# Scores in batches of four, two and two units, V placed by VectorE between them

## The chip, the cores and the metric

One Trainium2 chip, eight cores, each with its own 128 query rows; no core waits for another. The metric is the device time of the slowest core in microseconds, the median over several runs.

## What is computed

A cross-attention layer and an expert feed-forward layer, fp32, for 4 batches of 256 rows with 128 features:

```python
Q, K, V = heads(layernorm(x) @ w_q.T), heads(ctx @ w_k.T), heads(ctx @ w_v.T)   # 16 heads of 8
scores = where(mask == 0, -1e9, Q @ K.T / sqrt(8))                              # 256 keys
x1 = x + softmax(scores) @ V @ w_o.T + b_o
x2 = layernorm(x1)
y = x1 + experts(x2, top 8 of 32, from 2 of 4 groups) + shared_mlp(x2)
```

Each core takes one batch's 256 keys and half of its queries.

## The kernel before

Everything is laid out once per core, without loops over tiles; each engine's list of instructions is written by hand in the order in which it runs, and semaphores join the engines. What sets the order around the change is these five lists alone.

The 16 heads form 8 units of two heads. Per unit: TensorE writes the mask into a bank (`mask_bias`, L259, one 512-column bf16 product), adds the scores of both heads (`batch_scores`, L272; four units at a time, each in one row group of 32 rows, two heads, two passes each for fp32, 16 records in all), VectorE takes the negated row maxima of the unit (`row_max`, L549), ScalarE makes the two exponentials with their row sums (`exponentials`, L466, an ACTIVATE and the reading of its accumulator), TensorE turns the 128x256 probabilities of each head (`turn`, L286), VectorE or ScalarE copies the turned unit to SBUF (`turned_copy`, L555 and L475; `last_copy`, L566 and L473), and TensorE multiplies with V (`sum_values`, L314) into one bank `o_ps`.

V is projected (L346) and placed (`place_values`, L485) in a wide zeroed tile. The reciprocals of the row sums (L571) are widened to 128 columns (L575), turned (`turn_sums`, L353), copied (L501), and multiply the summed values (L603, which gives `oT`). From there the chain goes on: projection (L384, L386; L379 and L382 add the residual), statistics, router on VectorE, and the experts' products (L403, L411, L429) on TensorE.

The accumulation memory has 8 banks: `s_ps` five (scores of unit u in bank u mod 5), `t_ps` two (turned unit u in bank u mod 2), `o_ps` one. `m_ps` is the last bank of `s_ps`. V's projection lies in `o_ps`; K, the turned x and Q in `t_ps`.

The order before. TensorE: masks 0 to 4, scores of units 0 to 3, V's projection, turn 0, mask 5, turn 1, masks 6 and 7, scores of units 4 to 7, turns 2, 3 and 4, value products 0 to 3, turns 5, 6 and the first head of 7, value products 4 and 5, the last head of 7, the turned sums, value products 6 and 7. ScalarE: exponentials of units 0 to 3, copy 1, placement of V, exponentials 4 to 7, copy 6, half of copy 7, copy of the turned sums. VectorE: maxima 0 to 3, statistics of x, copy 0, their aggregation, maxima 4 and 5, copy 2, maximum 6, copy 3, maximum 7, copies 4 and 5, statistics of the output weights, reciprocal, their aggregation, widening, half of copy 7. GpSimd centres x (L243) and the output weights (L246) once their aggregations are there.

The waits which the change touches are `copied(u)` (the copy that frees a turned bank or lets the value products go), `p_ready` (counts exponentials), `v_ready` (V placed), `last_turned` and `turned`.

Of the kernel before, what the change touches and what calls it, by code (L numbers as in the profile page):

```python
# [27 lines left out]
GH = 4  # L28
# [5 lines left out]
ACT_UNITS = (1, 6, 7)  # L34
# [29 lines left out]
def build(nc, x, kpack, qpack, vpack, rows, mask, wgT, wuT, wdT, out):  # L64
    with ExitStack() as ctx:
# [41 lines left out]
        z, zinv1, zinv = sb("z", [P, H]), sb("zinv1", [P, H]), sb("zinv", [P, GH, H // GH, DK])  # L107
# [59 lines left out]
        def copied(u):  # L167

            by_act = sum(x <= u for x in ACT_UNITS)
            return (pT_act, by_act) if u in ACT_UNITS else (pT_dve, u + 1 - by_act)  # L170

        k_place, v_place = t_ps[:, 0, 0:S], o_ps[:, 0:KC * P]
# [17 lines left out]
        def t_bank(u):  # L190
            return t_ps[:, u % T_RING, :]

        def s_bank(u):

            return s_ps[:, u % S_RING, :]
# [5 lines left out]
        def t_place(u, i):  # L201

            if u == UNITS - 1 and i == 0:
                return s_bank(UNITS - BATCH + 1)[:, 0:KC * P].rearrange("k (c q) -> k c q", c=KC)
            return t_bank(u).rearrange("k (c i q) -> k c i q", c=KC, i=UH)[:, :, i, :]
# [51 lines left out]
        def _(pe):  # L257
# [4 lines left out]
            def batch_scores(b):  # L262
# [6 lines left out]
                for i in range(UH):  # L269
                    for j in range(BATCH):  # L270
# [6 lines left out]
            def masked(u):  # L277

                if u >= S_RING:
                    pe.wait_ge(p_ready, UH * (u - S_RING + 1))  # L280
                mask_bias(s_bank(u), UH)

            def turn_head(u, i):
                pe.wait_ge(p_ready, UH * u + i + 1)
# [4 lines left out]
            def turn(u):  # L289

                if u >= T_RING:
                    pe.wait_ge(*copied(u - T_RING))
# [3 lines left out]
            def turn_last(i):  # L296
                if i == 0:
                    turn_head(UNITS - 1, 0).then_inc(last_turned, 1)
                else:
                    pe.wait_ge(*copied(UNITS - 1 - T_RING))  # L300
                    turn_head(UNITS - 1, 1).then_inc(turned, 1)

            def sum_values(u):
                pe.wait_ge(*copied(u))
                if u == UNITS - 1:
                    pe.wait_ge(pT_dve, UNITS - len(ACT_UNITS) + 1)
                if u == 0:

                    pe.wait_ge(v_ready, KC)
# [30 lines left out]
            for u in range(S_RING):  # L340
                masked(u)
            batch_scores(0)

            pe.wait_ge(d_v, 16)
            for c in range(KC):
# [3 lines left out]

            def turn_sums():  # L350

                pe.wait_ge(zinv_ready, 1)
                nc.tensor.transpose(m_ps[:, 0:P], zinv[:, :, :, :].rearrange("q r s d -> q (r s d)"),  # L353
                                    ident).then_inc(zT_ps, 1)

            turn(0)
# [372 lines left out]
```

## Time and profile before

| | |
|---|---|
| Runs shown | 41.08, 41.14, 41.18 us; median 41.14 |
| The profiled execution | 40.95 us |
| Its span on the slowest core (core 5) | 39.2 us; all cores 38.0 to 39.2 |
| PE busy | 33.1 us (85%) |
| DVE busy | 21.5 us (55%) |
| ACT busy | 17.0 us (43%) |
| POOL busy | 6.5 us (16%) |

The span is what the profiler sees from the first to the last instruction of a core; the device time also holds what lies around it. PE is TensorE's products, DVE VectorE, ACT ScalarE, POOL GpSimd. A busy share is an average over stages with different limits, so the stage that the change touches (8 to 23 us) is read by itself. In a timeline row stand the start, the duration, the engine, the line of the kernel, the operation, the tile written and the tile read, the shapes, how many instructions are merged into the row, and in brackets the idle time ahead of it and what ended that. Recorded durations overlap: the next instruction of an engine often starts before the one before it is shown as ended, so the cost in a queue is the distance between starts.

### The profile page before, as it was taken

The page shows a single profiled execution, that of the slowest core. Times are in us where ns is not written, and L with a number is a line of the kernel's source. Part 1 is how long each engine was busy: PE and PEld are TensorE (multiplying, and loading weights), DVE is VectorE, ACT ScalarE, POOL GpSimd, SP SyncE. Part 2 cuts the span into 40 slices and gives each one's busy share as a digit, 9 for nine tenths or more (in the row PEclk, how much of TensorE's full clock was granted, in tenths as well). Part 3 has the DMA queues.
Part 4 walks back from the last instruction along what each step waited for, and adds up shares of the span by engine and source line. Part 5 has one row for each costly group of instructions (what it writes and reads, how often), then busy time and mean ns, then how long its engine had stood idle before and what let it go on. Part 6 is the DMA issues. An engine that isn't in the chain of part 4 may idle for free.

```text
span 39.2 us, 748 instructions; the slowest of 8 cores (38.0 to 39.2 us)
## 1 busy us (share of the span) xinstructions
PE 33.1 (85%) x273; PEld 23.6 (60%) x273; DVE 21.5 (55%) x67; ACT 17.0 (43%) x53; POOL 6.5 (16%) x15
## 2 busy tenths in 40 slices
PE   2999999699929979829999996999999979999600
PEld 1333233445605346528767784999999959999400
DVE  0004240270499902999989026258886789797200
ACT  0860003000069999499875504196625664100000
POOL 4800500904000060000004100500000009400000
PEclk9999999999999999999999999999999999999999
DMA  0169779999999899610000000000100000000010
GB/s 0 16 235 262 41 132 219 230 338 338 364 347 347 302 356 347 267 44 0 17 0 0 0 0 0 0 0 0 25 0 0 0 0 0 0 8 0 0 41 26
DMA packets 1444, 4.21 MB, mean 108 GB/s; under 512 B 160, under 2 KB 1056, under 8 KB 1056
## 3 DMA queue, kind: packets, MB, share of 16 engines
q1 hardware_dynamic: 1296, 3.97, 34.6%
q10 hardware_dynamic: 144, 0.20, 1.4%
q8 instruction: 2, 0.03, 0.4%
q14 instruction: 2, 0.02, 0.1%
HBM read 4.10 MB, written 0.07 MB: 106 GB/s over the span
## 4 chain that ended last, share of the span: by engine, by line
PE 74%; ACT 9%; DVE 8%; issue 1%
PE s_ps L325 13%; PE o_ps L429 10%; PE s_ps L411 9%; PE t_ps L403 9%; PE o_ps L314 7%; ACT prob L466 7%; PE t_ps L286 6%; PE s_ps L272 5%; DVE minus_top L549 5%; PE s_ps L259 4%; PE t_ps L330 3%; DVE probT L555 2%; ACT gate L518 2%; PE t_ps L336 1%; PE s_ps L379 1%
## 5 line engine op out<-in xcount | busy, mean ns | idle before, releaser
L466 ACT ACTIVATE prob<-s_ps,minus_top 128x256 f32<-128x256 f32 x16 | 7.3, 480 | 5.4 <-DVE minus_top L549 5.3
L549 DVE TENSOR_REDUCE minus_top<-s_ps 128x2 f32<-128x512 f32 x8 | 5.1, 684 | 3.3 <-PE s_ps L272 3.3
L286 PE MATMUL t_ps<-q_in,prob 128*128 128x128 f32 x30 | 5.2, 288 | 1.7 <-DVE probT L555 0.9
L325 PE MATMUL s_ps<-const-bfloat16-1.0 128*32 128x512 bf16 x13 | 5.0, 553 | 0.8 <-PEq L721 0.8
L286 PEld LDWEIGHTS t_ps<-q_in,prob 128*128 128x128 f32 x30 | 3.1, 141 | 3.7 <-ACT prob L466 1.6
L403 PE MATMUL t_ps<-x2T,wg_sb 128*128 128x128 f32 x34 | 4.5, 278 | 0.2 <-ACT gate L518 0.2
L403 PEld LDWEIGHTS t_ps<-x2T,wg_sb 128*128 128x128 f32 x34 | 4.1, 192 | 0.4 <-ACT gate L518 0.4
L429 PE MATMUL o_ps<-wd_sb,hid 128*128 128x128 f32 x34 | 4.0, 275 | 0.0
L411 PE MATMUL s_ps<-x1cT,wu_sb 128*128 128x128 f32 x32 | 3.9, 278 | 0.0
L429 PEld LDWEIGHTS o_ps<-wd_sb,hid 128*128 128x128 f32 x34 | 3.9, 192 | 0.0
L518 ACT ACTIVATE gate<-t_ps 128x512 f32<-128x512 f32 (+2 forms) x6 | 2.7, 472 | 2.6 <-PE t_ps L403 2.6
L411 PEld LDWEIGHTS s_ps<-x1cT,wu_sb 128*128 128x128 f32 x32 | 3.7, 192 | 0.0
L325 PEld LDWEIGHTS s_ps<-const-bfloat16-1.0 128*32 128x32 bf16 x13 | 1.5, 127 | 3.6 <-issue 3.3
L555 DVE COPY probT<-t_ps 128x512 f32<-128x512 f32 x5 | 3.4, 682 | 0.1
L466 ACT ACTIVATION_READ_ACCUMULATOR prob<-s_ps,minus_top 128x1 f32 x16 | 3.4, 212 | 0.0
L619 DVE TENSOR_TENSOR hid<-gw_sb,s_ps 128x512 f32<-128x512 f32 (+1 forms) x5 | 2.8, 579 | 0.4 <-POOL gw_sb L254 0.3
L314 PE MATMUL o_ps<-probT,v_wide 128*32 128x128 f32 x64 | 3.0, 278 | 0.0
L259 PE MATMUL s_ps<-bias,identb 128*128 128x512 bf16 x8 | 2.4, 379 | 0.3 <-ACT prob L466 0.3
L627 DVE TENSOR_TENSOR gw_sb<-s_ps,gate 128x512 f32<-128x512 f32 (+1 forms) x4 | 2.2, 554 | 0.6 <-ACT gate L518 0.6
L254 POOL TENSOR_TENSOR gw_sb<-gate,up_sb 128x512 f32<-128x512 f32 x1 | 1.3, 1276 | 7.4 <-ACT gate L518 7.4
L314 PEld LDWEIGHTS o_ps<-probT,v_wide 128*32 128x32 f32 x64 | 2.1, 109 | 0.6 <-issue 0.3
L272 PE MATMUL s_ps<-kT,q_placed 32*128 32x256 f32 x32 | 2.3, 400 | 0.0
(98 smaller groups left out, 34.8 us busy)
## 6 DMA issues: line engine op xcount, KB each, us to landing
wg_sb<-in_wgT SPq DMA_DIRECT2D x1, 1088.0 KB, 8.6
wu_sb<-in_wuT SPq DMA_DIRECT2D x1, 1088.0 KB, 11.5
wd_sb<-in_wdT SPq DMA_DIRECT2D x1, 1088.0 KB, 14.0
k_in<-in_kpack ACTq DMA_DIRECT2D x1, 192.0 KB, 2.9
v_in<-in_vpack SPq DMA_DIRECT2D x1, 144.0 KB, 5.1
q_in<-in_qpack SPq DMA_DIRECT2D x1, 130.0 KB, 2.8
mask_sb<-in_mask SPq DMA_DIRECT2D x1, 128.0 KB, 5.1
row_sb<-in_rows SPq DMA_DIRECT2D x1, 80.0 KB, 6.3
```

What stands on the lines that cost most here:

```text
L259: nc.tensor.matmul(place, identb[:, :], bias[:, :].unsqueeze(1).broadcast_to([P, heads, S]), start=True, stop=False, skip_group_check=True)
L272: last = nc.tensor.matmul(s_place(BATCH * b + j, i), q_placed[rows_of, UH * b + i, :], kT[rows_of, :], start=False, stop=True, skip_group_ ...
L286: last = nc.tensor.transpose(t_place(u, i)[:, c, :], prob[:, u, i, c * P:(c + 1) * P], ident)
L314: last = nc.tensor.matmul(o_ps[ROWS * r:ROWS * (r + 1), 0:P], v_wide[:, c, slot * P + ROWS * r:slot * P + ROWS * (r + 1)], probT[:, u, c, ...
L325: nc.tensor.matmul(bank[0:ROWS, :], ones[:, 0:ROWS], ones, start=True, stop=True, skip_group_check=True)
L403: last = nc.tensor.matmul(g_place(k)[:, i * P:(i + 1) * P], wg_sb[:, (first + i) * P:(first + i + 1) * P], x2T[:, :], start=True, stop=True)
L411: last = nc.tensor.matmul(u_place(k)[:, i * P:(i + 1) * P], wu_sb[:, (first + i) * P:(first + i + 1) * P], (x1cT if k else x2T)[:, :], sta ...
L429: last = nc.tensor.matmul(o_ps[:, 0:D], hid[:, k, i * P:(i + 1) * P], wd_sb[:, first + i, :], start=(k == 0), stop=(k == NFG - 1 and i == ...
L466: nc.scalar.activation(prob[:, u, i, :], s_place(u, i), ACT.Exp, bias=minus_top[:, h:h + 1], accum_out=z[:, h:h + 1]).then_inc(p_ready, 1)
L518: nc.scalar.activation(gate[:, k, 0:count * P], g_place(k), ACT.Silu).then_inc(gate_ready, 1)
L549: nc.vector.tensor_reduce(minus_top[:, UH * u:UH * (u + 1)], s_bank(u).rearrange("q (i k) -> q i k", k=S), AX.X, ALU.max, negate=True).the ...
L555: nc.vector.tensor_copy(probT[:, u, :, :].rearrange("k c q -> k (c q)"), t_bank(u)).then_inc(pT_dve, 1)
```

## The change

The scores come in three batches: units 0 to 3, then 4 and 5 (`groups` 0 and 1 of the second batch), then 6 and 7. Unit 5 has its scores in `o_ps`, units 6 and 7 in banks 0 and 1 of `s_ps`. Units 2, 3 and 4 are turned onto their own score banks (`OWN_BANK`) once both of their exponentials are done; the two heads of unit 7 into banks 2 and 3 of `s_ps`. V is projected into the second half of `t_ps` bank 1, after both parts of the placed queries are there, and VectorE places it, between maxima 3 and 4. ScalarE has all exponentials in one stretch, then copies 4 and 6; the other copies are VectorE's. The sums are kept in the order in which they are turned, and turned into bank 0 of `s_ps` ahead of the value products of units 2 to 7. The statistics of x and of the output weights stand on VectorE behind copy 2, their aggregations behind copy 3. The wait for the copied sums ahead of L379 goes.

```diff
@@ -31,7 +31,8 @@
 S_RING, T_RING = 5, 2
-ACT_UNITS = (1, 6, 7)
+OWN_BANK = (2, 3, 4)
+DVE_COPIES, ACT_COPIES = (0, 1, 2, 3, 5), (4, 6)
 ROWS = P // GH
@@ -104,7 +105,7 @@
         probT = sb("probT", [P, UNITS, KC, UH * P])
-        z, zinv1, zinv = sb("z", [P, H]), sb("zinv1", [P, H]), sb("zinv", [P, GH, H // GH, DK])
+        z, zinv, zinv_wide = sb("z", [P, GH, NGRP]), sb("zinv", [P, H]), sb("zinv_wide", [P, H, DK])
         zT, oT = sb("zT", [P, P]), sb("oT", [P, P])
@@ -166,10 +167,12 @@
-            by_act = sum(x <= u for x in ACT_UNITS)
-            return (pT_act, by_act) if u in ACT_UNITS else (pT_dve, u + 1 - by_act)
-        k_place, v_place = t_ps[:, 0, 0:S], o_ps[:, 0:KC * P]
+            if u in ACT_COPIES:
+                return pT_act, ACT_COPIES.index(u) + 1
+            return pT_dve, len(DVE_COPIES) + UH if u == UNITS - 1 else DVE_COPIES.index(u) + 1
+        k_place, v_place = t_ps[:, 0, 0:S], t_ps[:, 1, 2 * P:(2 + KC) * P]
+        zT_place = s_ps[:, 0, 0:P]
         xnT_place, q_place = t_ps[:, 1, 0:P], t_ps[:, 1, P:2 * P]
@@ -188,11 +191,11 @@
         def t_bank(u):
-            return t_ps[:, u % T_RING, :]
+            return s_ps[:, u, :] if u in OWN_BANK else t_ps[:, u % (T_RING + 3), :]
...
-            return s_ps[:, u % S_RING, :]
+            return o_ps[:, :] if u == S_RING else s_ps[:, u % (S_RING + 1), :]
@@ -200,8 +203,8 @@
-            if u == UNITS - 1 and i == 0:
-                return s_bank(UNITS - BATCH + 1)[:, 0:KC * P].rearrange("k (c q) -> k c q", c=KC)
+            if u == UNITS - 1:
+                return s_ps[:, T_RING + i, 0:KC * P].rearrange("k (c q) -> k c q", c=KC)
             return t_bank(u).rearrange("k (c i q) -> k c i q", c=KC, i=UH)[:, :, i, :]
@@ -259,7 +262,7 @@
-            def batch_scores(b):
+            def batch_scores(b, groups):
@@ -267,7 +270,7 @@
                 for i in range(UH):
-                    for j in range(BATCH):
+                    for j in groups:
                         rows_of = slice(ROWS * j, ROWS * (j + 1))
@@ -276,37 +279,36 @@
-                if u >= S_RING:
-                    pe.wait_ge(p_ready, UH * (u - S_RING + 1))
+                if u > S_RING:
+                    pe.wait_ge(p_ready, UH * (u - S_RING))
                 mask_bias(s_bank(u), UH)
...
             def turn_head(u, i):
-                pe.wait_ge(p_ready, UH * u + i + 1)
+                pe.wait_ge(p_ready, UH * u + (UH if u in OWN_BANK else i + 1))
                 for c in range(KC):
...
-                if u >= T_RING:
-                    pe.wait_ge(*copied(u - T_RING))
+                if u == 1:
+                    pe.wait_ge(v_ready, KC)
+                if u >= T_RING + len(OWN_BANK):
+                    pe.wait_ge(*copied(u - T_RING - len(OWN_BANK)))
                 turn_head(u, 0)
...
-            def turn_last(i):
-                if i == 0:
-                    turn_head(UNITS - 1, 0).then_inc(last_turned, 1)
-                else:
-                    pe.wait_ge(*copied(UNITS - 1 - T_RING))
-                    turn_head(UNITS - 1, 1).then_inc(turned, 1)
+            def turn_last():
+                pe.wait_ge(*copied(T_RING))
+                turn_head(UNITS - 1, 0).then_inc(last_turned, 1)
+                pe.wait_ge(*copied(T_RING + 1))
+                turn_head(UNITS - 1, 1).then_inc(turned, 1)
...
                 pe.wait_ge(*copied(u))
-                if u == UNITS - 1:
-                    pe.wait_ge(pT_dve, UNITS - len(ACT_UNITS) + 1)
                 if u == 0:
...
-                    pe.wait_ge(v_ready, KC)
+                    pe.wait_ge(p_ready, UH * (S_RING + 1))
                 for c in range(KC):
@@ -337,45 +339,42 @@
             pe.wait_ge(bias_ready, 1)
-            for u in range(S_RING):
+            for u in range(BATCH):
                 masked(u)
-            batch_scores(0)
+            batch_scores(0, range(BATCH))
...
             pe.wait_ge(d_v, 16)
+            pe.wait_ge(q_placed_ready, UH)
             for c in range(KC):
...
+            masked(4)
+            masked(5)
+            batch_scores(1, (0, 1))
+            turn(0)
+            masked(6)
+            turn(1)
+            masked(7)
+            batch_scores(1, (2, 3))
+            for u in range(2, 6):
+                turn(u)
             def turn_sums():
...
                 pe.wait_ge(zinv_ready, 1)
-                nc.tensor.transpose(m_ps[:, 0:P], zinv[:, :, :, :].rearrange("q r s d -> q (r s d)"),
-                                    ident).then_inc(zT_ps, 1)
-            turn(0)
-            masked(5)
-            turn(1)
-            masked(6)
-            masked(7)
-            batch_scores(1)
-            turn(2)
-            turn(3)
-            turn(4)
-            for u in range(BATCH):
+                nc.tensor.transpose(zT_place, zinv_wide[:, :, :].rearrange("q h d -> q (h d)"), ident).then_inc(zT_ps, 1)
+            sum_values(0)
+            sum_values(1)
+            turn(6)
+            turn_last()
+            turn_sums()
+            for u in range(2, UNITS):
                 sum_values(u)
-            turn(5)
-            turn(6)
-            turn_last(0)
-            sum_values(4)
-            sum_values(5)
-            turn_last(1)
-            turn_sums()
-            sum_values(6)
-            sum_values(7)
...
             pe.wait_ge(xb_ready, 1)
-            pe.wait_ge(zT_ready, 1)
             nc.tensor.matmul(m_ps[:, 0:D], ident, xb[:, :], start=True, stop=False)
@@ -463,42 +462,22 @@
                     h = UH * u + i
+                    slot, r = divmod(h, GH)
                     nc.scalar.activation(prob[:, u, i, :], s_place(u, i),
                                          ACT.Exp, bias=minus_top[:, h:h + 1],
-                                         accum_out=z[:, h:h + 1]).then_inc(p_ready, 1)
+                                         accum_out=z[:, r, slot:slot + 1]).then_inc(p_ready, 1)
...
                 act.wait_ge(turned, u + 1)
-                if u == UNITS - 1:
-                    nc.scalar.activation(probT[:, u, :, P:2 * P], t_place(u, 1), ACT.Copy).then_inc(pT_act, 1)
-                    return
                 nc.scalar.activation(probT[:, u, :, :].rearrange("k c q -> k (c q)"), t_bank(u),
...
-            def place_values():
-                act.wait_ge(v_ps, 1)
-                act.wait_ge(pool_set, 1)
-                for c in range(KC):
-                    placed = v_wide[:, c, :].rearrange("p (s w) -> p s w", s=NGRP)[:, :, 0:P].rearrange(
-                        "p s (r w) -> p s r w", r=GH)[:, :, :, 0:DK]
-                    nc.scalar.activation(placed, v_place[:, c * P:(c + 1) * P].rearrange("p (s r d) -> p s r d", s=NGRP, d=DK),
-                                         ACT.Copy).then_inc(v_ready, 1)
-            exponentials(0)
-            exponentials(1)
-            exponentials(2)
-            exponentials(3)
-            turned_copy(1)
-            place_values()
-            exponentials(4)
-            exponentials(5)
-            exponentials(6)
-            exponentials(7)
+            for u in range(UNITS):
+                exponentials(u)
+            turned_copy(4)
             turned_copy(6)
-            turned_copy(7)
             act.wait_ge(zT_ps, 1)
-            nc.scalar.activation(zT[:, :], m_ps[:, 0:P], ACT.Copy).then_inc(zT_ready, 1)
+            nc.scalar.activation(zT[:, :], zT_place, ACT.Copy).then_inc(zT_ready, 1)
@@ -560,43 +539,53 @@
-            def last_copy():
+            def place_values():
+                dve.wait_ge(v_ps, 1)
+                dve.wait_ge(pool_set, 1)
+                for c in range(KC):
+                    placed = v_wide[:, c, :].rearrange("p (s w) -> p s w", s=NGRP)[:, :, 0:P].rearrange(
+                        "p s (r w) -> p s r w", r=GH)[:, :, :, 0:DK]
+                    nc.vector.tensor_copy(placed, v_place[:, c * P:(c + 1) * P].rearrange(
+                        "p (s r d) -> p s r d", s=NGRP, d=DK)).then_inc(v_ready, 1)
+            def last_copy(i):
                 u = UNITS - 1
-                dve.wait_ge(last_turned, 1)
-                nc.vector.tensor_copy(probT[:, u, :, 0:P], t_place(u, 0)).then_inc(pT_dve, 1)
+                if i == 0:
+                    dve.wait_ge(last_turned, 1)
+                else:
+                    dve.wait_ge(turned, UNITS)
+                nc.vector.tensor_copy(probT[:, u, :, i * P:(i + 1) * P], t_place(u, i)).then_inc(pT_dve, 1)
...
                 dve.wait_ge(p_ready, H)
-                ready = nc.vector.reciprocal(zinv1[:, :], z[:, :])
-                dve.wait_ge(wo_stats_ready, 1)
-                nc.vector.bn_aggr(wo_mean_var[:, :], wo_stats[:, :]).then_inc(wo_mean_ready, 1)
-                link(ready)
-                nc.vector.tensor_copy(zinv[:, :, :, :],
-                                      zinv1[:, :].rearrange("q (s r) -> q r s", r=GH).unsqueeze(3).broadcast_to(
-                                          [P, GH, H // GH, DK])).then_inc(zinv_ready, 1)
-            row_max(0)
-            row_max(1)
-            row_max(2)
-            row_max(3)
+                link(nc.vector.reciprocal(zinv[:, :], z[:, :, :].rearrange("q r s -> q (r s)")))
+                nc.vector.tensor_copy(zinv_wide[:, :, :], zinv[:, :].unsqueeze(2).broadcast_to([P, H, DK])).then_inc(zinv_ready, 1)
+            for u in range(BATCH):
+                row_max(u)
+            place_values()
+            row_max(4)
+            turned_copy(0)
+            row_max(5)
+            turned_copy(1)
+            row_max(6)
+            row_max(7)
+            turned_copy(2)
             dve.wait_ge(xb_ready, 1)
             nc.vector.bn_stats(xb_stats[:, :], xb[:, :]).then_inc(xb_stats_ready, 1)
-            turned_copy(0)
+            nc.vector.bn_stats(wo_stats[:, :], wo).then_inc(wo_stats_ready, 1)
+            turned_copy(3)
             dve.wait_ge(xb_stats_ready, 1)
             nc.vector.bn_aggr(xb_mean_var[:, :], xb_stats[:, :]).then_inc(xb_mean_ready, 1)
-            row_max(4)
-            row_max(5)
-            turned_copy(2)
-            row_max(6)
-            turned_copy(3)
-            row_max(7)
-            turned_copy(4)
+            dve.wait_ge(wo_stats_ready, 1)
+            nc.vector.bn_aggr(wo_mean_var[:, :], wo_stats[:, :]).then_inc(wo_mean_ready, 1)
+            over_sums()
             turned_copy(5)
-            nc.vector.bn_stats(wo_stats[:, :], wo).then_inc(wo_stats_ready, 1)
-            over_sums()
-            last_copy()
+            last_copy(0)
+            last_copy(1)
...
```

## Rows read from the trace of the kernel before

**Rows 1.** Chain that ended last: start us, us, what.

```profile
17.40 0.66 PE t_ps L286 x4
```

**Rows 2.** Timeline of ScalarE, 11 to 20.2 us.

```profile
11.08 0.47 ACT L466 ACTIVATE prob<-s_ps,minus_top 128x256 f32<-128x256 f32 x1 [4.74 <-DVE minus_top L549]
...
14.68 0.64 ACT L475 ACTIVATE probT<-t_ps 128x512 f32<-128x512 f32 x1
15.16 0.49 ACT L485 ACTIVATE v_wide<-o_ps 128x128 f32<-128x128 f32 x2
16.18 0.47 ACT L466 ACTIVATE prob<-s_ps,minus_top 128x256 f32<-128x256 f32 x1 [0.53 <-DVE minus_top L549]
...
19.17 0.47 ACT L466 ACTIVATE prob<-s_ps,minus_top 128x256 f32<-128x256 f32 x1
...
19.64 0.47 ACT L466 ACTIVATE prob<-s_ps,minus_top 128x256 f32<-128x256 f32 x1
19.99 0.20 ACT L466 ACTIVATION_READ_ACCUMULATOR prob<-s_ps,minus_top 128x1 f32 x1
```

**Rows 3.** Timeline of VectorE, 10 to 23 us.

```profile
10.35 2.48 DVE L549 TENSOR_REDUCE minus_top<-s_ps 128x2 f32<-128x512 f32 x4 [1.54 <-PE s_ps L272]
12.75 0.28 DVE L585 BATCH_NORM_STATS2 xb_stats<-xb 128x6 f32<-128x128 f32 x1
12.95 0.67 DVE L555 COPY probT<-t_ps 128x512 f32<-128x512 f32 x1
...
20.66 0.24 DVE L571 RECIPROCAL zinv<-z 128x16 f32<-128x16 f32 x1
20.81 0.15 DVE L573 BATCH_NORM_AGGREGATE wo_mean_var<-wo_stats 128x2 f32<-128x6 f32 x1
20.93 0.23 DVE L575 COPY zinv<-zinv 128x128 f32<-128x128 f32 x1
21.07 0.42 DVE L566 COPY probT<-s_ps 128x256 f32<-128x256 f32 x1
22.80 0.29 DVE L603 TENSOR_TENSOR oT<-o_ps,zT 128x128 f32<-128x128 f32 x1 [1.31 <-PE o_ps L314]
```

**Rows 4.** Timeline of TensorE's products, 8 to 23 us.

```profile
8.02 1.24 PE L259 MATMUL s_ps<-bias,identb 128*128 128x512 bf16 x5
...
10.26 0.71 PE L346 MATMUL o_ps<-v_in,k_in 128*128 128x128 f32 x4
...
14.29 1.15 PE L272 MATMUL s_ps<-kT,q_placed 32*128 32x256 f32 x16
...
20.59 0.66 PE L314 MATMUL o_ps<-probT,v_wide 128*32 128x128 f32 x16
21.18 0.44 PE L286 MATMUL t_ps<-q_in,prob 128*128 128x128 f32 x2
21.46 0.27 PE L353 MATMUL s_ps<-q_in,zinv 128*128 128x128 f32 x1
21.66 1.07 PE L314 MATMUL o_ps<-probT,v_wide 128*32 128x128 f32 x16
22.66 0.49 PE L379 MATMUL s_ps<-xb,q_in 128*128 128x128 f32 x2
```

**Rows 5.** Timeline of GpSimd.

```profile
21.06 0.60 POOL L246 TENSOR_SCALAR wo_centred<-v_in,wo_mean_var 128x128 f32<-128x128 f32 x1 [6.63 <-DVE wo_mean_var L573]
```

**Rows 6.** TensorE at the start; busy PE, PEld, DVE, ACT, POOL, clock of a stretch.

```profile
0.76 4.00 PE L325 MATMUL s_ps<-const-bfloat16-1.0 128*32 128x512 bf16 x9 [0.76 <-PEq L721]
...
5.84 1.04 PE L325 MATMUL s_ps<-const-bfloat16-1.0 128*32 128x512 bf16 x4
...
16.00:18.00 2.00, 1.06 (x11) 0.66 (x9) 2.00 (x5) 1.82 (x9) 0.00 (x0) 1.00 0.26 100
```

**Rows 7.** The last load: its issue, and its KB and us to landing.

```profile
3.98 1.65 SPq L218 DMA_DIRECT2D wd_sb<-in_wdT  x1
...
wd_sb<-in_wdT SPq DMA_DIRECT2D x1, 1088.0 KB, 14.0
```

## The prediction

> **What bounds the kernel now.** I read the cores first (38.0 to 39.2 us, all at full granted clock, the page shows the slowest, core 5), then the chain that ended last, then the timeline of one engine after another between 7 and 23 us.
>
> From 17.4 us to the end of attention the chain is TensorE's [rows 1]; ahead of that it runs over probabilities and maxima, and the wait that sets it is ScalarE's. The ScalarE timeline shows it [rows 2]: sixteen exponentials, one each 0.45 us ((14.68 - 11.08) / 8), need 7.2 us, but go from 11.08 to 20.19 us. In between, ScalarE starts a turned copy at 14.68 and places V from 15.16, then waits 0.53 us for the maxima of unit 4: from the end of the eighth exponential's slot (14.68) to the ninth (16.18) are 1.50 us. The maximum of unit 6 comes late too: after six exponentials the thirteenth could begin at 16.18 + 2.70 = 18.88, and begins at 19.17, 0.29 us later. From the last probability (20.19) to the multiplication that ends attention (22.80) pass 2.61 us [rows 2, 3]. All behind it (projection, normalisation, experts) is untouched by the change and hangs on that multiplication.
>
> **The change, part by part.**
>
> *First batch.* Four mask products instead of five ahead of the first scores. Five took 1.24 us, the last of them 0.38, so one is worth (1.24 - 0.38) / 4 = 0.21 us [rows 4]. The first scores, the first maximum and the first exponential move up by 0.21: maximum 0 to 10.14, exponential 0 to 10.87. The queries for it are placed long before.
>
> *ScalarE.* It now does nothing but exponentials from the first to the last. Fed in time, the last starts at 10.87 + 15 x 0.45 = 17.62 instead of 19.64, and its probability is there 0.55 us later, at 18.17 instead of 20.19: 2.02 us earlier (0.21 + 1.50 + 0.29, less rounding).
>
> *Can TensorE feed it?* V's four products (10.05 to 10.76), masks 4 and 5, then the scores of units 4 and 5. A batch of 16 products took 1.15 us [rows 4]; with two row groups instead of four I bound it between half of that and the same, and take the same, as the groups run beside each other in the row. So the new third batch costs up to one batch more (about 1.1 us) on TensorE, which before, with V's products done at 10.97, only waited for the first probability (11.08 + 0.55). Scores 4 and 5 stand at about 12.4; maximum 4 isn't reached before 12.93. Turn 0 follows (to 12.9), mask 6, and turn 1, which now waits until V is placed, as V lies in its bank. Behind that wait stand mask 7 and scores 6 and 7. V is placed at about 13.03 (below), so turn 1 runs from 13.08, and scores 6 and 7 are complete at about 15.05.
>
> *VectorE* becomes a full queue. A 512-wide maximum or copy costs 0.60 us of queue ((2.48 - 0.68) / 3 [rows 3]), a 128-wide statistic 0.20 (12.75 to 12.95), an aggregation 0.12. Placing V, 128 wide from the scores' memory, has no row on VectorE. Bounds: 0.14, the slot of the 128-wide copy at 20.93, and 0.60, that of a 512-wide one; I take 0.20, the slot of the statistic of the same width. From 10.14: four maxima to 12.53; two placements to 12.93; maximum 4 at 12.93, copy 0, maximum 5 at 14.13, copy 1, maximum 6 at 15.33, maximum 7 at 15.93, copy 2, to 17.12; two statistics to 17.52; copy 3 to 18.12; two aggregations to 18.37. Exponential 8 wants its maximum at 14.46 and has it at 13.6; exponential 10 wants it at 15.36 (has it 14.8), exponential 12 at 16.26 (16.0), exponential 14 at 17.16 (16.6). The tightest spare is 0.2 us at unit 6, and scores 6 and 7 are 0.3 us ahead of its maximum. So the exponentials run without a gap.
>
> *After the last exponential.* Probabilities at 18.17, VectorE free at 18.37: reciprocal, 0.27 us to the widening (20.66 to 20.93), 0.23 for that: ready at 18.89. TensorE has turned all eight units by then (the last head needs copy 3, at 18.2, and ends at about 18.7); it turns the sums at 18.95, and 0.20 later starts the value products of units 2 to 7 (21.46 to 21.66 [rows 4]). A pair of units without a wait costs 0.59 us (20.59 to 21.18, the next start), so three pairs 1.77: to 20.92. The two behind each other of before, units 6 and 7, took 1.00 (21.66 to 22.66), as unit 7 waited. The copies lie beside it: copy 5 ready at 19.5 (wanted 20.3), the last halves at 20.15 (wanted 20.6), units 4 and 6 by ScalarE at 18.7 and 19.2. The multiplication started 0.14 us behind the slot at 22.66, so it starts at 21.06: 2.89 us after the last probability, where it was 2.61. Of 2.02 us gained, 0.28 go back, because four units' value products now stand behind the sums' turn.
>
> *Costed at nothing.* The centring of x on GpSimd moves from 13.8 to about 18.4, and that of the output weights to about 19.0, 0.60 us each [rows 5]; both are done by 19.6, wanted at 21.2. The wait that is dropped ahead of the product at 22.66 was long met. The new bank for unit 5 asks the value products to wait for the twelfth probability (16.4), when copies 0 and 1 are long there. The weights of the last stage, issued at 3.98, land 14.0 us later, at 18.0 [rows 7], and are wanted after 30 us. No DMA is moved.
>
> **Sum:** 22.80 - 21.06 = 1.74 us. The profiled execution took 40.95 us (span 39.2); it becomes 39.21. The median of the runs shown, 41.14, stands 0.19 above it, so I forecast 39.4. About 0.2% (0.08 us) is what a measurement of this kernel can tell from no change.
>
> **Rivals.**
>
> *A. GpSimd holds up the widening.* The centring of x now starts some 0.25 us after its aggregation begins (as 20.81 to 21.06 [rows 3, 5]), at 18.37, and runs to 18.97, just when VectorE issues the widening (18.66), on which the sums' turn and all six units hang. If it must stand back, it starts 0.31 us later: 39.7. Against it: at 21.06 the GpSimd operation started while the widening still ran to 21.16, and took its 0.60 us. That overlap is short and in the other order, so it stays a rival. The Trainium skill's page "SBUF — State Buffer", section "Who interferes with whom", says that copies of VectorE between SBUF operands can take a port pair shared with GpSimd, and that the second to issue blocks fully until the first is done; by that rule the widening would lose those 0.31 us.
>
> *B. VectorE's queue is longer than I count.* It has no idle time from 10.14 on, and reaches the reciprocal 0.15 us after the last probability; every further tenth goes through in full. Placements at the slot of a 512-wide copy would add 0.8 us: 40.2. At 0.33 each, the duration of one of ScalarE's [rows 2], 0.3 us: 39.7. A late score batch 6/7 acts in the same way.
>
> *C. Slower, by TensorE's clock.* Nine 512-column products took 4.00 us, 0.44 each, the level of 1.2 GHz, and four later ones 1.04 us, (1.04 - 0.38) / 3 = 0.22 each, that of 2.4 GHz [rows 6]. Between scores 6/7 and the sums' turn (15.0 to 18.95) TensorE has only transposes, two units of value products, and waits. If the clock fell there and stayed low for four us of work, two us would be added: 41.4. It decides against the change from 3.5 us of low clock on. Against it: before, 16 to 18 us held 1.06 us of TensorE's work in 2.00, at granted clock 1.00 [rows 6]; the new stretch is fuller. The Trainium skill's "TensorE: Matmul & The Clock Gate", Part 4, says that transposes don't count as busy in the same way, which speaks for this rival; the trace of before doesn't bear it out.
>
> *D. The exponentials aren't what counts*, as something else releases the tail (weights, GpSimd): 41.1. All transfers land by 18 us on this core [rows 7], and the chain names none.
>
> **Chances.** Forecast 0.64, with its own range 39.1 to 39.6; A 0.12; B 0.16; C 0.05; D 0.03. Range 39.1 to 40.2: forecast, A, and B with its upper bound. Faster 0.92 (forecast, A, B), same 0.03 (D), slower 0.05 (C).
>
> **What would show it.** Right: sixteen exponentials 0.45 us apart with no gap, first at 10.87, last at 17.62; VectorE without idle from 10.14 to the reciprocal at about 18.4; placements 0.20 apart; sums turned near 18.95; the value products of six units in 1.77 us; the multiplication near 21.06; clock 1.00. Wrong: a gap ahead of exponential 8 or 12, a reciprocal later than 18.6, a widening that begins only when the centring of x ends, or products at double spacing after 15 us.

## The result, and the profile after

The changed kernel took 39.29 us in the median of four runs (39.18 to 39.41), against 41.11 for the kernel before beside it: 0.9565 of its time, 95% interval 0.9517 to 0.9614, which is 1.8 us less (1.6 to 2.0). The forecast was 39.4, range 39.1 to 40.2. The profiled execution took 39.21 us, its slowest core 37.3, all eight cores at granted clock 1.00. (In the last experiment below, two cores ran their last stage at a lower granted clock, and the kernel before measured 41.9 us beside it, so its whole time is compared with no other run's.)

The ScalarE timeline of the changed kernel, core 6 (start, duration, engine, line, operation, tiles, shapes, count, idle time ahead), is to be held against [rows 2]:

```profile
11.04 0.47 ACT L466 ACTIVATE prob<-s_ps,minus_top 128x256 f32<-128x256 f32 x1 [4.70 <-DVE minus_top L528]
...
14.19 0.50 ACT L466 ACTIVATE prob<-s_ps,minus_top 128x256 f32<-128x256 f32 x1
...
14.64 0.51 ACT L466 ACTIVATE prob<-s_ps,minus_top 128x256 f32<-128x256 f32 x1
...
17.79 0.56 ACT L466 ACTIVATE prob<-s_ps,minus_top 128x256 f32<-128x256 f32 x1
18.14 0.29 ACT L466 ACTIVATION_READ_ACCUMULATOR prob<-s_ps,minus_top 128x1 f32 x1
```

The gap of 1.50 us after the eighth exponential is gone: the ninth follows at 14.64, and the sixteenth starts (17.79 - 11.04) = 6.75 us = 15 x 0.45 behind the first. No exponential waits for a maximum.

Its VectorE timeline, against [rows 3]:

```profile
10.31 2.48 DVE L528 TENSOR_REDUCE minus_top<-s_ps 128x2 f32<-128x512 f32 x4 [1.16 <-PE s_ps L275]
12.71 0.48 DVE L549 COPY v_wide<-t_ps 128x128 f32<-128x128 f32 x2
13.11 0.68 DVE L528 TENSOR_REDUCE minus_top<-s_ps 128x2 f32<-128x512 f32 x1
...
17.68 0.68 DVE L534 COPY probT<-s_ps 128x512 f32<-128x512 f32 x1
18.27 0.18 DVE L582 BATCH_NORM_AGGREGATE xb_mean_var<-xb_stats 128x2 f32<-128x6 f32 x1
18.36 0.15 DVE L584 BATCH_NORM_AGGREGATE wo_mean_var<-wo_stats 128x2 f32<-128x6 f32 x1
18.47 0.26 DVE L563 RECIPROCAL zinv<-z 128x16 f32<-128x16 f32 x1
18.76 0.23 DVE L564 COPY zinv_wide<-zinv 128x128 f32<-128x128 f32 x1
18.91 0.68 DVE L534 COPY probT<-t_ps 128x512 f32<-128x512 f32 x1
19.51 0.74 DVE L558 COPY probT<-s_ps 128x256 f32<-128x256 f32 x2
21.01 0.29 DVE L592 TENSOR_TENSOR oT<-o_ps,zT 128x128 f32<-128x128 f32 x1 [0.76 <-PE o_ps L316]
```

From 10.31 to the last half copy (19.51 + 0.74 = 20.25) no row has idle time ahead of it. The two placements take 0.40 us of the queue (12.71 to 13.11). The reciprocal starts at 18.47, 0.04 us behind the end of the last accumulator reading (18.14 + 0.29 = 18.43).

TensorE, against [rows 4]:

```profile
8.19 1.03 PE L262 MATMUL s_ps<-bias,identb 128*128 128x512 bf16 x4
...
14.05 1.13 PE L275 MATMUL s_ps<-kT,q_placed 32*128 32x256 f32 x8
...
19.05 0.33 PE L367 MATMUL s_ps<-q_in,zinv_wide 128*128 128x128 f32 x1
19.30 1.63 PE L316 MATMUL o_ps<-probT,v_wide 128*32 128x128 f32 x48
20.87 0.49 PE L378 MATMUL s_ps<-xb,q_in 128*128 128x128 f32 x2
```

Eight score records of two row groups take 1.13 us, as sixteen of four did (1.15): the two small batches cost TensorE one full batch more. Six units of value products take 1.57 us from 19.30 to the next start. The row of busy times for 16 to 18 us shows TensorE without a pause at full clock, where [rows 6] had 1.06 us of work (stretch; PE, PEld, DVE, ACT, POOL busy; granted clock; DMA share; GB/s):

```profile
16.00:18.00 2.00, 2.00 (x29) 1.59 (x28) 2.00 (x6) 2.00 (x11) 0.00 (x0) 1.00 0.84 339
```

The chain that ended last has changed engine: from the first maximum to the widening it is now VectorE's queue, and behind that TensorE's value products (start us, us, what).

```profile
10.92 1.88 DVE minus_top L528 x3
12.80 0.39 DVE v_wide L549 x2
...
18.51 0.22 DVE zinv L563
...
18.76 0.25 DVE zinv_wide L564
...
19.05 0.33 PE s_ps L367
19.38 1.56 PE o_ps L316 x46
```

**A measure finer than the whole time.** The start of attention varies by tenths from core to core and from run to run: on the eight cores of the changed kernel the first maximum stood at 9.14 to 10.31 us; the reason is not traced here. Within attention every distance repeats: from the first maximum to the multiplication (L603 before, L592 after) the eight cores of one profile agree within 0.05 us in every kernel here. I call it the attention stretch. It was 22.80 - 10.35 = 12.45 us and is 21.01 - 10.31 = 10.70. Behind the multiplication nothing moved: from there to the last addition are 36.86 - 22.80 = 14.06 us before and 35.07 - 21.01 = 14.06 after, and 14.06 to 14.07 on every core of every profile here but the two cores named above.

```profile
36.86 0.29 DVE L677 TENSOR_TENSOR y_sb<-o_ps,x 128x128 f32<-128x128 f32 x1 [0.88 <-PE o_ps L429]
```

```profile
35.07 0.29 DVE L666 TENSOR_TENSOR y_sb<-o_ps,x 128x128 f32<-128x128 f32 x1 [0.88 <-PE o_ps L428]
```

The experiments are read by the attention stretch, with the whole time beside it. The whole time holds one more part, which lies outside the profiled span: the time less the longest span of its cores was 1.74 to 1.86 us in the 47 runs of the kernel before that stood beside experiments 1 to 11, and 1.88 to 2.15 in the eight runs of the changed kernel. So about 0.2 us of what the span gained is lost outside it. What lies there no trace shows.

### The profile page after: what moved, and what is told of

The parts are those of the page before. It is cut to its first block, busy times and chain, and to the rows that moved or that the text cites. A ratio compares the mean times of both kernels' runs of the same rounds, so it can differ in the third digit from the quotient of the medians.

```text
span 37.3 us, 746 instructions; the slowest of 8 cores (36.2 to 37.3 us)
## 1 busy us (share of the span) xinstructions
PE 33.2 (89%) x273; PEld 23.9 (64%) x273; DVE 22.1 (59%) x70; ACT 16.1 (43%) x50; POOL 6.4 (17%) x15
## 4 chain that ended last, share of the span: by engine, by line
PE 65%; DVE 24%; ACT 2%; issue 2%
PE s_ps L327 14%; DVE minus_top L528 12%; PE o_ps L428 10%; PE s_ps L410 10%; PE t_ps L402 10%; DVE probT L534 6%; PE o_ps L316 4%; PE t_ps L332 3%; PE s_ps L275 3%; PE s_ps L262 2%; ACT gate L497 2%; PE t_ps L338 1%; PE s_ps L378 1%; PE t_ps L393 1%; DVE v_wide L549 1%
## 5 line engine op out<-in xcount | busy, mean ns | idle before, releaser
L466 ACT ACTIVATE prob<-s_ps,minus_top 128x256 f32<-128x256 f32 x14 | 6.5, 506 | 4.7 <-DVE minus_top L528 4.7
L528 DVE TENSOR_REDUCE minus_top<-s_ps 128x2 f32<-128x512 f32 x7 | 4.4, 681 | 1.2 <-PE s_ps L275 1.2
L275 PE MATMUL s_ps<-kT,q_placed 32*128 32x256 f32 x28 | 3.4, 401 | 0.0
L275 PEld LDWEIGHTS s_ps<-kT,q_placed 32*128 32x128 f32 x28 | 2.1, 184 | 1.3 <-issue 1.2
L289 PE MATMUL t_ps<-q_in,prob 128*128 128x128 f32 x16 | 2.6, 285 | 0.0
L289 PE MATMUL s_ps<-q_in,prob 128*128 128x128 f32 x16 | 2.4, 280 | 0.0
L289 PEld LDWEIGHTS t_ps<-q_in,prob 128*128 128x128 f32 x16 | 1.7, 140 | 1.0 <-DVE v_wide L549 0.4
L316 PE MATMUL o_ps<-probT,v_wide 128*32 128x128 f32 x64 | 2.3, 277 | 0.0
```

The lines of the kernel that those rows point to most:

```text
L275: last = nc.tensor.matmul(s_place(BATCH * b + j, i), q_placed[rows_of, UH * b + i, :], kT[rows_of, :], start=False, stop=True, skip_group_ ...
L289: last = nc.tensor.transpose(t_place(u, i)[:, c, :], prob[:, u, i, c * P:(c + 1) * P], ident)
L316: last = nc.tensor.matmul(o_ps[ROWS * r:ROWS * (r + 1), 0:P], v_wide[:, c, slot * P + ROWS * r:slot * P + ROWS * (r + 1)], probT[:, u, c, ...
L466: nc.scalar.activation(prob[:, u, i, :], s_place(u, i), ACT.Exp, bias=minus_top[:, h:h + 1], accum_out=z[:, r, slot:slot + 1]).then_inc(p_ ...
L528: nc.vector.tensor_reduce(minus_top[:, UH * u:UH * (u + 1)], s_bank(u).rearrange("q (i k) -> q i k", k=S), AX.X, ALU.max, negate=True).the ...
```

## The experiments

**1. Four masks first, in the kernel before.**

```diff
-            for u in range(S_RING):
+            for u in range(BATCH):
                 masked(u)
             batch_scores(0)
...
+            masked(4)
             turn(0)
```

> The kernel before, with four masks instead of five ahead of the first scores; the fifth goes behind V's projection. Theory (the mask is 0.21 us of the chain, and everything behind the first scores moves with it): first maximum and last exponential 0.21 us earlier, 40.9 us against 41.1. Rival (the second score batch is held by something that doesn't move): first maximum earlier, maximum of unit 4 not, 41.1.

Measured: 40.92 us, ratio 0.9965 (0.9939 to 0.999), that is 0.14 us less (0.04 to 0.25). From the first mask product to the first maximum 10.17 - 8.05 = 2.12 us instead of 10.35 - 8.02 = 2.33; the attention stretch stays at 12.45, so the second batch moved along.

```profile
8.05 1.02 PE L259 MATMUL s_ps<-bias,identb 128*128 128x512 bf16 x4
```

The term of 0.21 us holds.

**2. V placed by VectorE, in the kernel before** (`place_values` as in the change, behind maximum 3; V still in `o_ps`).

```diff
             turned_copy(1)
-            place_values()
             exponentials(4)
...
             row_max(3)
+            place_values()
```

> The kernel before, with V placed by VectorE behind maximum 3 instead of by ScalarE between units 3 and 4. Theory (ScalarE's gap there is set by the late scores of unit 4, the placement only fills it): the wait ahead of exponential 8 grows from 0.53 to about 1.0 us, exponential 8 stays where it is, 41.1 us. Rival (the gap is ScalarE's own work): exponential 8 is 0.49 us earlier, 40.6.

Measured: 41.06 us, ratio 1.0016 (0.9992 to 1.0041). The attention stretch is 12.45. On the slowest core the first maximum stands at 10.66, so exponential 8 starts 16.50 - 10.66 = 5.84 us behind it, where it was 16.18 - 10.35 = 5.83. ScalarE's wait ahead of it grew from 0.53 us to 0.87, not to 1.0, as the wait is now counted from the end of the copy (14.99 + 0.64) and no longer from the placement that overlapped it:

```profile
14.99 0.64 ACT L475 ACTIVATE probT<-t_ps 128x512 f32<-128x512 f32 x1
16.50 0.47 ACT L466 ACTIVATE prob<-s_ps,minus_top 128x256 f32<-128x256 f32 x1 [0.87 <-DVE minus_top L538]
```

The work taken from ScalarE alone became waiting. The theory holds, the rival falls.

**3. One batch for units 4 to 7, in the changed kernel.**

```diff
-            batch_scores(1, (0, 1))
...
-            batch_scores(1, (2, 3))
+            batch_scores(1, range(BATCH))
...
+            turned_copy(0)
+            turned_copy(1)
             row_max(4)
-            turned_copy(0)
             row_max(5)
-            turned_copy(1)
             row_max(6)
```

> The changed kernel, but with the scores of units 4 to 7 in one batch again, behind mask 7, and copies 0 and 1 ahead of maximum 4 on VectorE. Theory (the early scores of units 4 and 5 are what closes the gap of ScalarE): scores 4 to 7 complete near 15.0, exponential 8 at 15.8 instead of 14.6, everything behind 1.1 us later, 40.4 us. Rival (freeing ScalarE of copy and placement closes it): within 0.3 us of the changed kernel, 39.3 to 39.6.

Measured: 40.47 us, ratio 0.9855 (0.9809 to 0.9901); attention stretch 22.26 - 10.30 = 11.96, 1.26 us longer.

```profile
15.93 0.47 ACT L465 ACTIVATE prob<-s_ps,minus_top 128x256 f32<-128x256 f32 x1 [1.14 <-DVE minus_top L527]
```

```profile
15.20 0.69 DVE L527 TENSOR_REDUCE minus_top<-s_ps 128x2 f32<-128x512 f32 x1 [0.58 <-PE s_ps L275]
```

ScalarE's gap is back, with neither a copy nor V on it. The edit also put two copies ahead of maximum 4, but VectorE was done with them and waited 0.58 us for the scores. So it was the scores of units 4 and 5, early, that closed the gap.

**4. V placed by ScalarE, between units 0 and 1, in the changed kernel.**

```diff
-            for u in range(UNITS):
+            exponentials(0)
+            place_values()
+            for u in range(1, UNITS):
                 exponentials(u)
```

> The changed kernel, but with V placed by ScalarE, between units 0 and 1. Theory (the row of exponentials is the bound, VectorE's queue only just behind it): every exponential from the third on 0.49 us later, last probability and reciprocal 0.45 us later, 39.75 us. Rival (VectorE's queue is the bound, and is 0.40 us shorter here): no slower than the changed kernel, 39.3 or less.

Measured: 39.61 us, ratio 0.9644 (0.9613 to 0.9675); attention stretch 21.39 - 10.25 = 11.14, 0.44 us longer. VectorE, 0.40 us lighter, now waits for ScalarE ahead of the reciprocal, and the widening is longer than before:

```profile
18.70 0.60 POOL L249 TENSOR_SCALAR wo_centred<-v_in,wo_mean_var 128x128 f32<-128x128 f32 x1
18.75 0.25 DVE L565 RECIPROCAL zinv<-z 128x16 f32<-128x16 f32 x1 [0.69 <-ACT prob L466]
19.04 0.34 DVE L566 COPY zinv_wide<-zinv 128x128 f32<-128x128 f32 x1
```

The exponentials bound it, as the theory said; but the sum was put together differently. Among exponentials the two placements cost ScalarE 0.32 us (11.89 to 12.21), not 0.49, so the reciprocal is 0.34 later; the rest of 0.44 is the widening, 0.34 us long instead of 0.23, beside a GpSimd operation (experiments 8 and 10).

**5. One more 512-wide copy on VectorE.**

```diff
+            dve.wait_ge(turned, 3)
+            nc.vector.tensor_copy(spare[:, :], t_bank(2))
             turned_copy(2)
```

> The changed kernel with one more 512-wide copy on VectorE (0.60 us, to a spare tile) ahead of copy 2. Theory (VectorE's queue has under 0.1 us to spare at the reciprocal): reciprocal, sums' turn and multiplication 0.5 to 0.6 us later, 39.85 us. Rival (the exponentials alone bound it and VectorE has room): under 0.2 us later.

Measured: 39.94 us, ratio 0.9735 (0.9698 to 0.9772); attention stretch 21.73 - 10.44 = 11.29, 0.59 us longer for 0.60 us of queue.

```profile
19.27 0.61 POOL L247 TENSOR_SCALAR xb_centred<-xb,xb_mean_var 128x128 f32<-128x128 f32 x1 [9.81 <-DVE xb_mean_var L585]
```

```profile
19.41 0.30 DVE L565 COPY zinv_wide<-zinv 128x128 f32<-128x128 f32 x1
```

That the two agree so well is chance. The widening starts 19.41 - 10.44 = 8.97 us into the stretch instead of 18.76 - 10.31 = 8.45, 0.52 later, so VectorE had 0.08 us to spare; the other 0.07 is the widening itself, 0.30 us long instead of 0.23 beside GpSimd (experiments 8 and 10). With 4, both engines are near their limit: load on either goes through but for less than 0.1 us.

**6 and 7. The tail on TensorE.** In 6, value products 2 and 3 ahead of the sums' turn; in 7, the last half copy goes to ScalarE as well, ahead of the copied sums.

```diff
+            sum_values(2)
+            sum_values(3)
             turn_sums()
-            for u in range(2, UNITS):
+            for u in range(4, UNITS):
                 sum_values(u)
```

> The changed kernel with the value products of units 2 and 3 ahead of the sums' turn instead of behind it. Theory (the tail is TensorE's three pairs behind the reciprocal; two units fit into its wait before): the last value product is bounded by VectorE's last half copy at 20.25, multiplication 0.1 to 0.2 us earlier, 39.15 us. Rival (the turned sums' own way, reciprocal to ScalarE's copy, sets the multiplication): no change, or later by the 0.15 us that the turn moves.

> As the run before, and the last half copy of unit 7 made by ScalarE instead of VectorE. Theory: the last copy is ready near 19.9, all value products run without a wait, multiplication 0.3 us earlier than in the changed kernel, 39.0 us. Rival (the copies aren't what is late): the same as the run before.

Measured: 6: 39.50 us, ratio 0.9608 (0.9569 to 0.9647), attention stretch 21.32 - 10.61 = 10.71. 7: 39.18 us, ratio 0.9511 (0.9467 to 0.9554), attention stretch 21.10 - 10.38 = 10.72. Neither gains anything within attention. The whole time of 7 is 0.32 us below that of 6, and the two intervals don't overlap; since attention and all behind it repeat, the difference lies elsewhere. The time less the longest span was 1.75 to 1.81 us in the six runs of 7 and 1.85 to 2.06 in those of 6. It was 1.73 to 1.82 in the runs of 12, which has the same half copy on ScalarE. So this copy's move seems to win back, outside the span, what the changed kernel lost there; by what means stays open. The changed kernel itself gave 0.9565 and, in 11, 0.9595. The timeline of 7 says why attention gains nothing:

```profile
18.20 0.86 PE L289 MATMUL s_ps<-q_in,prob 128*128 128x128 f32 x4
19.00 0.66 PE L318 MATMUL o_ps<-probT,v_wide 128*32 128x128 f32 x16
19.58 0.33 PE L369 MATMUL s_ps<-q_in,zinv_wide 128*128 128x128 f32 x1
19.84 1.10 PE L318 MATMUL o_ps<-probT,v_wide 128*32 128x128 f32 x32
```

The pair 2 and 3 could begin only 19.00 - 10.38 = 8.62 us into the stretch, 0.12 ahead of where the sums' turn stood (19.05 - 10.31 = 8.74), as the last transposes end there. It fills 0.58 us, and there is now one more change between transposes and value products: 0.26 us from the sums' turn (19.58) to the next product (19.84). Both theories, that the wait ahead of the sums' turn had room for a pair, fell.

**8. Two equal copies between SBUF tiles, with GpSimd idle and at work.**

```diff
             place_queries(1)
+            nc.vector.tensor_copy(spare[:, 0, :], q_in[:, 0:S])
...
             over_sums()
+            nc.vector.tensor_copy(spare[:, 1, :], q_in[:, 0:S])
             turned_copy(5)
```

> The changed kernel with two equal 256-wide fp32 copies between SBUF tiles on VectorE: one behind the placed queries, where GpSimd is idle, one behind the widening, while GpSimd centres x and the output weights (18.55 to 19.75). Theory (this kernel's copies don't wait for GpSimd): both take the same time. Rival A of the prediction (GpSimd holds the second): the second copy, or one of the two GpSimd operations, is longer by 0.2 us or more, or starts late.

Measured: 39.67 us, in one run.

```profile
8.30 0.28 DVE L542 COPY spare<-q_in 128x256 f32<-128x256 f32 x1
...
18.75 0.23 DVE L566 COPY zinv_wide<-zinv 128x128 f32<-128x128 f32 x1
18.90 0.40 DVE L588 COPY spare<-q_in 128x256 f32<-128x256 f32 x1
```

```profile
19.81 0.74 DVE L560 COPY probT<-s_ps 128x256 f32<-128x256 f32 x2
```

```profile
18.53 0.62 POOL L247 TENSOR_SCALAR xb_centred<-xb,xb_mean_var 128x128 f32<-128x128 f32 x1 [7.41 <-DVE xb_mean_var L584]
```

The same copy took 0.28 us and 0.40 us. On all eight cores it is 0.28 and 0.39 to 0.40. So rival A's mechanism is there, at a smaller price, and the theory of this run is wrong. The second copy, 0.32 us of queue, also made the attention stretch 21.31 - 10.30 = 11.01, 0.31 longer, although the widening was not touched: it delayed only the copies behind it. From the end of the last of them to the multiplication are 21.31 - (19.81 + 0.74) = 0.76 us, as in the changed kernel (21.01 - 20.25). Their room, which the prediction put at 0.45 us, was none.

**10. The cause of the longer widening, on the kernel of 4.**

```diff
             pool.wait_ge(wo_mean_ready, 1)
+            pool.wait_ge(zinv_ready, 1)
```

> The kernel of the run with V placed by ScalarE, in which the widening took 0.34 us instead of 0.23 while GpSimd centred the output weights; here GpSimd centres them only once the widening is done. Theory (GpSimd's operation held the widening): the widening takes 0.23 us, the sums' turn and the multiplication are 0.11 us earlier than in that run. Rival (the widening was longer for another reason): no difference.

Measured: the widening took 0.23 us, the attention stretch 21.35 - 10.31 = 11.04 on the slowest core, where it was 11.14, and 11.02 on most, where it was 11.13 or 11.14: the 0.11 us predicted, to a hundredth. The whole time, 39.59 us, ratio 0.9625 (0.957 to 0.968), can't tell the two kernels apart.

```profile
19.10 0.23 DVE L567 COPY zinv_wide<-zinv 128x128 f32<-128x128 f32 x1
```

GpSimd's operation held the widening: shown by taking the overlap away.

**9 and 11. Turned units 2, 3 and 4 in the two old banks, and the changed kernel again.**

```diff
-OWN_BANK = (2, 3, 4)
+OWN_BANK = ()
...
-            return s_ps[:, u, :] if u in OWN_BANK else t_ps[:, u % (T_RING + 3), :]
+            return t_ps[:, u % T_RING, :]
```

> The changed kernel, but with units 2, 3 and 4 turned into the two old banks again, so that turns 2 to 6 wait for the copies of units 0 to 4. Theory (VectorE's copies come late in its queue, and only own banks let TensorE turn ahead of them): turn 4 waits for copy 2 (17.4), turn 5 for copy 3 (18.3), turn 6 for ScalarE's copy 4 (18.9), the sums' turn about 0.9 us later, multiplication 0.8 to 1.0 us later, 40.2 us. Rival (the copies are early enough, as maxima and exponentials are untouched): under 0.2 us later.

> The changed kernel itself, on the chip of these runs, as the one to compare with: 39.3 us, first maximum to multiplication 10.70 us.

Measured: 9: 40.83 us, ratio 0.9935 (0.9899 to 0.9972), attention stretch 22.49 - 10.38 = 12.11, 1.41 us longer. 11: 39.41 us, ratio 0.9595 (0.9537 to 0.9653), attention stretch 20.87 - 10.18 = 10.69.

```profile
17.50 0.66 PE L289 MATMUL t_ps<-q_in,prob 128*128 128x128 f32 x4 [1.14 <-DVE probT L534]
18.49 0.66 PE L289 MATMUL t_ps<-q_in,prob 128*128 128x128 f32 x4 [0.33 <-DVE probT L534]
19.07 0.66 PE L316 MATMUL o_ps<-probT,v_wide 128*32 128x128 f32 x16
...
20.59 0.27 PE L367 MATMUL s_ps<-q_in,zinv_wide 128*128 128x128 f32 x1
```

The waits stand at turns 4 and 5 (17.50 and 18.49), as expected; at turn 6, which was to wait for copy 4, none is shown. The price was 1.4, not 0.9: I had left out that value products 0 and 1 and the last three turns stand behind them on TensorE. The exponentials are untouched here, with the reciprocal at 18.54 - 10.38 = 8.16 us into the stretch as in the changed kernel, and 1.41 of the 1.75 us that attention gained are gone.

**12. Only the last half copy to ScalarE.** (The edit of 7 without that of 6.)

> The changed kernel with the last half copy of unit 7 made by ScalarE, behind copy 6, and nothing moved on TensorE. In the changed kernel unit 7's value products began 0.05 us behind the end of VectorE's last half copy (20.25), so the last copy, not TensorE, ended the tail. Theory: three pairs without a wait take 3 x 0.44 us, the multiplication comes 0.15 us earlier (10.55 us behind the first maximum instead of 10.70), 39.15 us against 39.3. Rival (TensorE's own pace, with its start behind the sums' turn, ends it): 10.70 as before.

Measured: 39.17 us. On core 0 the first maximum stands at 9.58, so the attention stretch is 20.27 - 9.58 = 10.69: no gain.

```profile
18.57 1.54 PE L318 MATMUL o_ps<-probT,v_wide 128*32 128x128 f32 x48
20.04 0.49 PE L380 MATMUL s_ps<-xb,q_in 128*128 128x128 f32 x2
```

```profile
20.27 0.29 DVE L595 TENSOR_TENSOR oT<-o_ps,zT 128x128 f32<-128x128 f32 x1 [1.08 <-PE o_ps L318]
```

TensorE's next product does come 0.10 us earlier (20.04 - 18.57 = 1.47 behind the first value product instead of 1.57), but the multiplication starts 1.70 us behind it, as it did (21.01 - 19.30 = 1.71). Experiments 4 and 9 show the same pair, 1.47 and 1.70. So the last copy and TensorE's own pace end the tail together: 0.76 us behind the copy and 1.70 us behind the first of these products are the same moment. The copy later costs (8), the copy earlier gives nothing. Why the products, once begun earlier, are not done earlier stays open: the ends of products in these records are modelled. None of the variants is faster than the changed kernel within attention.

## Why the prediction was right

The gain was sized as 22.80 - 21.06 = 1.74 us; the profiles give 22.80 - 21.01 = 1.79, and the medians of the whole time 1.82. The mechanism was right, but that the number came so near is in part luck: attention is 0.22 us shorter than forecast, while the slowest core began its masks 0.17 us later than before, and about 0.2 us went outside the span, where the forecast took a constant. Step by step:

- *First batch*, 0.21 us: shown by 1. On the slowest core of the changed kernel it hardly shows, as the query path there began its masks at 8.19 instead of 8.02 (0.17 us later). On equal fronts the gain would be 12.45 - 10.70 + 0.21 = 1.96 us; less the 0.2 outside the span, that is about the 1.8 measured.
- *Exponentials without a gap*: forecast as 15 x 0.45 us, and so it came. Experiments 2 and 3 show the cause: not the work taken from ScalarE by itself, but scores 4 and 5 in a small batch of their own. Once they come early, that work would cost time: V on ScalarE made the reciprocal 0.34 us later (4). And 9 shows that this alone is worth little without banks to turn into.
- *TensorE can feed it*: a half batch costs as much as a full one (1.13 against 1.15 us), as taken.
- *VectorE's queue*: placements 0.20 us each, as taken. Rival B's condition was not met. Its mechanism is real: 0.60 us of load made the widening start 0.52 us later (5). The spare ahead of the reciprocal is gone on ScalarE (4) and under 0.1 us on VectorE.
- *Three pairs of value products*: forecast 1.77 us, measured 1.57. This is the term that was mis-sized. I took 0.59 us for a pair from the start at 20.59 to that of the following transposes at 21.18, and that distance holds the change to the transposes once per pair; three pairs in a row pay it once. Run 12, where no copy holds them, has 1.47 us; if x is a pair and c the change, x + c = 0.59 and 3x + c = 1.47 give x = 0.44 and c = 0.15. Experiment 7, whose two pairs wait for no copy, has 20.88 - 19.84 = 1.04 us to the next product, and 2x + c is 1.03. What the 0.15 us consists of was not tested. Against the forecast's stretch of 21.06 - 10.14 = 10.92 the measured 10.70 is 0.22 shorter, nearly all of it here.
- *The copies lie beside it*: wrong about the room. Forecast ready at 20.15 and wanted at 20.6; they were ready at 20.25, and the multiplication hangs on them as much as on TensorE (8, 12). It cost nothing in the changed kernel, which is luck, and would have with any longer queue.
- *Rival A*, held at 0.12 with 0.31 us: the mechanism exists (8, 10), and the overlap that the rival feared came about, but at an offset at which it cost nothing. The prediction had no reason for that; it is luck. In the changed kernel the widening began 0.21 us into a GpSimd operation of 0.61 and took 0.23 us (18.76 against this row of core 6), as before:

```profile
18.55 0.61 POOL L246 TENSOR_SCALAR xb_centred<-xb,xb_mean_var 128x128 f32<-128x128 f32 x1 [7.55 <-DVE xb_mean_var L582]
```

  In 5 it began 0.14 us in and took 0.30, in 4 it began 0.34 us into the other operation and took 0.34.
- *Rival C*: granted clock 1.00 throughout. The stretch of transposes turned out full of work, not of waits; so a stretch with waits, which the rival was about, was not tested. *Rival D* fell with the result.

## What to carry to other kernels

When one engine has a gap, take away work from it only after asking what ended the gap: here the same move (V to VectorE) was worth nothing alone, and the small early batch was what closed it. Split a batch where its first half is needed, even if each half costs the feeding engine as much as the whole, as long as that engine was waiting. And when a duration is taken as the distance between starts, look at what the next start belongs to: a change of kind between them is counted each time.

## What the runs showed of the hardware

- A GpSimd operation holds up a copy of VectorE between SBUF tiles, but not for its whole length. The Trainium skill's "SBUF — State Buffer", section "Who interferes with whom", says that the second to issue blocks fully until the first is done. Here a copy that began 0.21 us into a 0.61 us operation took its usual 0.23 us; one that began 0.14 us in took 0.30 us, and one 0.34 us in took 0.34. Experiment 10 confirms the cause of the last; that the operation holds the ports only in parts of its recorded span is read from these offsets, and GpSimd's spans are rough, so it was not tested by itself. By that rule the changed kernel would have lost 0.4 us (19.16 - 18.76), and it lost at most 0.02; the measurement decides.
- Two row groups of scores take as long as four: 1.13 against 1.15 us.
- Within attention, start distances repeat to a few hundredths of a microsecond over cores, chips and runs (12.45 us in three kernels that leave that part alone), while whole times of one kernel differ by 0.2 us and more. Changes of 0.1 us were seen only that way.
